# Writing an LSTM's gate biases into PSUM by TensorE, and a new order of the loads, splits and first products ahead of sweep 0

### What does this kernel compute?

```python
def lstm_forward(x, h0, Wx, Wh, b):          # x (8, 512, 256), h0 (8, 256), Wx and Wh (256, 1024), b (1024)
    xW = jnp.einsum('ntd,dg->ntg', x, Wx) + b
    c0 = jnp.zeros_like(h0)
    def step(carry, xw_t):
        prev_h, prev_c = carry
        a = xw_t + prev_h @ Wh
        i, f, o = sigmoid(a[:, :256]), sigmoid(a[:, 256:512]), sigmoid(a[:, 512:768])
        g = jnp.tanh(a[:, 768:])
        next_c = f * prev_c + i * g
        next_h = o * jnp.tanh(next_c)
        return ((next_h, next_c), next_h)
    (_, _), hs = jax.lax.scan(step, (h0, c0), jnp.swapaxes(xW, 0, 1))
    return jnp.swapaxes(hs, 0, 1)
# result: x + lstm_forward(x, h0, Wx, Wh, b), float32
```

### What was edited?

TensorE now writes the biases: b is loaded twice into b_rows (rows 0 to 7 and 32 to 39), VectorE splits it into a high and a low fp16 part (b_parts), GpSimd builds b_chosen with a one in the two rows of each bias, and one product with start=True writes a bank of Z. All bias writes of VectorE and ScalarE, and TensorE's clearing and filling products, go. The Wx pieces of ScalarE's queue are issued ahead of x's second block; Wh is issued without waiting for Wx. TensorE multiplies the first 128 rows of Wx (k = 0) into both units of block 0 as soon as they are split, and the other 128 rows later. On VectorE three of the four pieces of wx_low stand ahead of sweep 0, between the splits of k = 0 and k = 1; the fourth stands after turn 6, and x_low of block 1 after turn 4. On ScalarE the two copies of x's second block (x_high, xT) move into the first turns of sweep 0. The end gets eight more guard columns, one for each bias row.

```diff
     wh_half = sb("wh_half", [P, C, GATES * HID], F16)
 
-    b_rows = sb("b_rows", [GATES * C + C, P])
+    SECOND = 32
+    b_rows = sb("b_rows", [SECOND + GATES * C, P])
+    b_high = sb("b_high", [SECOND + GATES * C, P], F16)
+    b_parts = sb("b_parts", [SECOND + GATES * C, P], F16)
...
+    def pe_start_z(b, c, half):
+
+        gate = O if half else I
+        chosen = b_chosen[:, :].rearrange("p (g c x) -> p g c x", c=C, x=1)[:, gate:gate + 2, c, :]
+        nc.tensor.matmul(bank(b, c, half).rearrange("p (g t) -> p g t", g=2), b_parts[:, :],
+                         chosen.to_broadcast([SECOND + GATES * C, 2, W]), start=True, stop=True,
+                         skip_group_check=True)
+
+    def pe_first_products(pe, b, c, k, ready=None):
+        pe.wait_ge(x_high_made, b + 1)
+        for g in ORDER:
+            pe.wait_ge(wx_high_made[OG if g in (G, O) else IF], k + 1)
+            mm = nc.tensor.matmul(z_of(b, c, g), gate_w(wx_parts[0], k, g, c), x_parts[0][b][:, k, :],
+                                  start=False, stop=True, skip_group_check=True)
+            if ready is not None and g in BANK_ENDS:
+                mm.then_inc(ready, 1)
...
-            pe.wait_ge(wx_low_made, (m - 2) * KD)
+            pe.wait_ge(wx_low_made, m)
...
-    def act_start_z(act, b, c, gs, both=True):
-        if both:
-            act.wait_ge(z_cleared, UNITS.index((b, c)) + 1)
-        for g in gs:
-            at = g * C + c
-            nc.scalar.activation(z_of(b, c, g), zeros[:, :], ACT.Identity,
-                                 bias=bT[:, at:at + 1]).then_inc(z_started[b][c], 1)
...
-    def dve_start_z(dve, b, c, gs, both=True):
-        if both:
-            dve.wait_ge(z_cleared, UNITS.index((b, c)) + 1)
-        for g in gs:
-            at = g * C + c
-            nc.vector.tensor_scalar(out=z_of(b, c, g), in0=zeros[:, :], scalar1=bT[:, at:at + 1], scalar2=None,
-                                    op0=ALU.add).then_inc(z_started[b][c], 1)
+    def dve_b_parts(dve):
+
+        second = slice(SECOND, SECOND + GATES * C)
+        dve.wait_ge(b_in, 48)
+        dve.wait_ge(b_parts_zeroed, 1)
+        nc.vector.tensor_scalar(out=b_high[second, :], in0=b_rows[second, :], scalar1=UP, scalar2=None,
+                                op0=ALU.mult).then_inc(b_high_made, 1)
+        nc.vector.tensor_scalar(out=b_parts[0:GATES * C, :], in0=b_rows[0:GATES * C, :], scalar1=UP, scalar2=None,
+                                op0=ALU.mult).then_inc(b_parts_made, 1)
+        dve.wait_ge(b_high_made, 1)
+        nc.vector.scalar_tensor_tensor(out=b_parts[second, :], in0=b_rows[second, :], scalar=UP, in1=b_high[second, :],
+                                       op0=ALU.mult, op1=ALU.subtract).then_inc(b_parts_made, 1)
 
     def dve_product(dve, s, m, b, c, cheap, by_tanh):
...
-        dve.wait_ge(wx_high_made[half], KD)
+        dve.wait_ge(wx_high_made[half], k + 1)
...
@@ -684,7 +712,6 @@
                 load_wx(sp, OG, k)
 
             for k in range(C):
-                sp.wait_ge(wx_in[OG][KD - 1], 16)
                 load_wh(sp, k)
 
             sp_y(sp, main)
...
+            nc.gpsimd.memset(b_parts[:, :], 0.0).then_inc(b_parts_zeroed, 1)
+            pool.wait_ge(ident_made, 1)
+            nc.gpsimd.tensor_tensor(b_chosen[:, :], ident[0:SECOND + GATES * C, 0:GATES * C],
+                                    ident[0:SECOND + GATES * C, SECOND:SECOND + GATES * C],
+                                    ALU.add).then_inc(b_chosen_made, 1)
+            nc.gpsimd.memset(nothing[:, :], 0.0).then_inc(nothing_made, 1)
             nc.gpsimd.memset(zeros[:, :], 0.0).then_inc(zeros_made, 1)
-
...
         def _(act):
-            act.dma_start(b_rows[0:GATES * C, :], b_in_dram.rearrange("(r n) -> r n", n=P)).then_inc(b_in, 16)
-            act.dma_start(b_rows[GATES * C:, :], h0.rearrange("(r n) -> r n", n=P)).then_inc(b_in, 16)
-            load_x(act, 1)
+            for first in (0, SECOND):
+                act.dma_start(b_rows[first:first + GATES * C, :],
+                              b_in_dram.rearrange("(r n) -> r n", n=P)).then_inc(b_in, 16)
+            act.dma_start(h0_rows[:, :], h0.rearrange("(r n) -> r n", n=P)).then_inc(b_in, 16)
             for k in range(KD):
                 load_wx(act, IF, k)
+            load_x(act, 1)
 
             nc.scalar.activation(spare[:, :], nc.const_aps.tensor(0.0, [P, 1], F32), ACT.Sigmoid)
             act_x_high(act, 0)
             act_xT(act, 0)
-            act.wait_ge(bT_copied, 1)
-            act.wait_ge(zeros_made, 1)
-            act_start_z(act, *UNITS[2], [G, O, I, F])
-
-            act.wait_ge(z_started[1][1], 1)
-            act_start_z(act, *UNITS[-1], [F], False)
-            act_x_high(act, 1)
-            act_xT(act, 1)
...
+                if now == turns[0]:
+                    act_x_high(act, 1)
                 if now:
                     m, b, c = now
                     act_tanh_cell(act, main, m, b, c, m < CHEAP, m >= BY_TANH)
...
                 if following == turns[1]:
-                    act_start_z(act, *UNITS[-1], [G, O])
+                    act_xT(act, 1)
...
         def _(dve):
+            dve_b_parts(dve)
             dve.wait_ge(bT_made, 1)
             nc.vector.tensor_scalar(out=bT[:, :], in0=BT_BANK[:, 0:GATES * C], scalar1=UP, scalar2=None,
                                     op0=ALU.mult).then_inc(bT_copied, 1)
             nc.vector.tensor_copy(h0T[:, :], BT_BANK[:, GATES * C:GATES * C + C]).then_inc(h0_copied, 1)
-            dve.wait_ge(bT_copied, 1)
-            dve.wait_ge(zeros_made, 1)
-            for b, c in UNITS[:2]:
-                dve_start_z(dve, b, c, [G, O, I, F])
-            dve.wait_ge(half_cleared, 1)
-            dve_start_z(dve, *UNITS[-1], [I], False)
+            dve_b_squares(dve)
+            dve_h0_square(dve)
             for half in (OG, IF):
-                for k in range(KD):
-                    dve_wx_high(dve, half, k)
+                dve_wx_high(dve, half, 0)
             dve_x_low(dve, 0)
-            dve_x_low(dve, 1)
+            for half in (OG, IF):
+                dve_wx_low(dve, half, 0)
+            for half in (OG, IF):
+                dve_wx_high(dve, half, 1)
+            dve_wx_low(dve, OG, 1)
...
-                if now in turns[4:12:2]:
-                    dve_wx_low(dve, OG if m == 1 else IF, b)
+                if now == turns[4]:
+                    dve_x_low(dve, 1)
+                if now == turns[6]:
+                    dve_wx_low(dve, IF, 1)
...
-            pe.wait_ge(nothing_made, 1)
+            pe.wait_ge(ident_made, 1)
+            pe_transpose_x(pe, 0)
+            pe.wait_ge(b_in, 48)
+            nc.tensor.transpose(BT_BANK[:, 0:GATES * C], b_rows[0:GATES * C, :], ident[0:GATES * C, 0:GATES * C])
+            nc.tensor.transpose(BT_BANK[:, GATES * C:GATES * C + C], h0_rows[:, :],
+                                ident[0:C, 0:C]).then_inc(bT_made, 1)
+            pe.wait_ge(b_chosen_made, 1)
+            pe.wait_ge(b_parts_made, 2)
             for b, c in UNITS[:-1]:
-                pe_clear_z(pe, b, c, z_cleared)
-
-            pe.wait_ge(ident_made, 1)
-            pe.wait_ge(b_in, 32)
-            nc.tensor.transpose(BT_BANK[:, 0:GATES * C + C], b_rows[:, :],
-                                ident[0:GATES * C + C, 0:GATES * C + C]).then_inc(bT_made, 1)
-            pe_transpose_x(pe, 0)
+                for half in (OG, IF):
+                    pe_start_z(b, c, half)
             pe.wait_ge(bT_copied, 1)
             pe.wait_ge(h0_copied, 1)
-            pe.wait_ge(zeros_made, 1)
-            pe_clear_z(pe, *UNITS[-1], half_cleared, [0])
-            pe.wait_ge(x_high_made, 1)
-            pe.wait_ge(xT_copied, 1)
-            for _ in range(WARM):
-                pe_zeros(XT_BANK[:, 0:W])
+            pe_start_z(*UNITS[-1], IF)
+            for c in range(C):
+                pe_first_products(pe, 0, c, 0)
+            for c in range(C):
+                pe_first_products(pe, 0, c, 1, main.z_ready[0][c])
             pe_transpose_x(pe, 1)
-            for b, c in UNITS:
-                if (b, c) == UNITS[2]:
-                    pe.wait_ge(x_high_made, BLOCKS)
-                    pe.wait_ge(xT_copied, BLOCKS)
-                    pe_clear_z(pe, *UNITS[-1], z_cleared, [1])
-                pe.wait_ge(x_high_made, b + 1)
-                pe.wait_ge(z_started[b][c], GATES)
-                for g in ORDER:
-                    if g in (G, I):
-                        pe.wait_ge(wx_high_made[OG if g == G else IF], KD)
-                    for k in range(KD):
-                        mm = nc.tensor.matmul(z_of(b, c, g), gate_w(wx_parts[0], k, g, c), x_parts[0][b][:, k, :],
-                                              start=False, stop=True, skip_group_check=True)
-                    if g in BANK_ENDS:
-                        mm.then_inc(main.z_ready[b][c], 1)
-
-                for _ in range(FILL[UNITS.index((b, c))]):
```

(53 more changed lines are left out.)

### What did one profiled run look like?

How to read it: one execution, slowest core, us unless ns; L and a number is a source line. 1 busy time by engine, 2 the same in 40 slices (tenths; PEclk the granted TensorE clock), 3 DMA queues, 4 the chain that set the end, 5 groups by cost and what they waited for, 6 DMA issues and landing times.

```text
span 107.5 us, 2014 instructions; the slowest of 8 cores (106.8 to 107.5 us)
## 1 busy us (share of the span) xinstructions
PE 86.0 (80%) x665; PEld 61.6 (57%) x665; DVE 98.7 (92%) x248; ACT 89.7 (83%) x225; POOL 4.1 (4%) x29
## 2 busy tenths in 40 slices
PE   5978984888988898888978889868878896669960
PEld 2453753655766576655766668545665684355750
DVE  0498699999999999999999999999999999998992
ACT  0696896988988798888999898989899999999830
POOL 7340000000000000000000000000000000000000
PEclk9999999999999999999999999999999999999999
DMA  2979200000000000000000000000000000000050
GB/s 80 244 251 294 108 0 0 9 3 0 0 0 0 0 6 0 0 0 0 0 6 0 3 0 0 0 0 6 0 3 0 0 0 0 6 0 0 0 166 32
DMA packets 1742, 3.27 MB, mean 30 GB/s; under 512 B 186, under 2 KB 708, under 8 KB 1732
## 3 DMA queue, kind: packets, MB, share of 16 engines
q1 hardware_dynamic: 1280, 2.36, 6.9%
q10 hardware_dynamic: 452, 0.79, 2.3%
HBM read 2.63 MB, written 0.52 MB: 29 GB/s over the span
## 4 chain that ended last, share of the span: by engine, by line
DVE 55%; ACT 19%; issue 11%; DMA 6%; PE 4%; ACTq 2%; DVEq 0%
DVE cell L505 21%; DVE product L493 8%; DVE H_int L517 7%; DMA wx<-Wx 6%; ACT gates L424 5%; ACT tanh_cell L445 4%; DVE H L521 4%; ACT gates L421 3%; ACT forget L440 2%; PE Z L966 2%; DVE delta L546 2%; DVE delta L533 2%; ACT gates L430 2%; PE Z L299 2%; DVE low_change L585 1%
## 5 line engine op out<-in xcount | busy, mean ns | idle before, releaser
L299 PE MATMUL Z<-delta,wh_round 128*128 128x256 f16 x352 | 46.2, 274 | 12.8 <-DVE delta L546 3.9
L299 PEld LDWEIGHTS Z<-delta,wh_round 128*128 128x128 f16 x352 | 31.4, 98 | 26.2 <-DVE delta L533 8.1
L421 ACT ACTIVATE gates<-Z 128x256 f32<-128x256 f32 (+1 forms) x52 | 19.9, 382 | 2.0 <-PE Z L299 1.4
L427 ACT ACTIVATE gates<-Z 128x512 f16<-128x512 f32 x24 | 14.4, 600 | 0.9 <-PE Z L966 0.9
L505 DVE TENSOR_TENSOR_SCAN cell<-gates,cell,product 128x256 f32<-128x256 f16 (+1 forms) x20 | 14.9, 744 | 0.1
L445 ACT ACTIVATE tanh<-cell 128x256 f16<-128x256 f32 x24 | 10.0, 419 | 5.2 <-DVE cell L505 4.2
L493 DVE TENSOR_TENSOR product<-gates 128x256 f16<-128x256 f16 (+1 forms) x40 | 13.5, 338 | 0.8 <-ACT gates L427 0.7
L505 DVE TENSOR_TENSOR_SCAN cell<-gates,product 128x256 f32<-128x256 f16 (+1 forms) x20 | 13.7, 683 | 0.1
L430 ACT ACTIVATE gates<-Z 128x768 f32<-128x768 f32 x16 | 13.0, 812 | 0.0
L445 ACT ACTIVATE tanh_cell<-cell 128x256 f32<-128x256 f32 x28 | 11.7, 420 | 1.5 <-DVE cell L505 1.3
L517 DVE SCALAR_TENSOR_TENSOR H_int<-gates,tanh 128x256 int16<-128x256 f16 x24 | 9.8, 408 | 0.0
(11 more groups left out here) (95 smaller groups left out, 123.4 us busy)
## 6 DMA issues: line engine op xcount, KB each, us to landing
wh<-Wh SPq DMA_DIRECT2D x2, 512.0 KB, 4.3
wx<-Wx SPq DMA_DIRECT2D x2, 256.0 KB, 4.6
wx<-Wx ACTq DMA_DIRECT2D x2, 256.0 KB, 6.9
x_rows<-x SPq DMA_DIRECT2D x1, 256.0 KB, 2.8
x_rows<-x ACTq DMA_DIRECT2D x1, 256.0 KB, 5.3
out<-y_rows SPq DMA_DIRECT2D x1, 256.0 KB, 2.9
out<-y_rows SPq DMA_DIRECT2D x2, 128.0 KB, 2.0
b_rows<-b ACTq DMA_DIRECT2D x1, 4.0 KB
```

The costliest lines, as they stand in the source:

```text
L299: mm = nc.tensor.matmul(z_of(b, target, g), gate_w(w, k, g, target), moved, start=False, stop=True, skip_group_check=True)
L421: nc.scalar.activation(gate_of(tiles, b, c, G), z_of(b, c, G), ACT.Tanh, scale=DOWN).then_inc(s.gate_done[b][c], 1)
L427: nc.scalar.activation(gate_of(tiles, b, c, I, 2), z_of(b, c, I, 2), ACT.Sigmoid, scale=DOWN).then_inc(s.gate_done[b][c], 1)
```

### How long did it take before?

| | us |
|---|---|
| median of 3 runs | 109.94 (109.69 to 109.97) |
| time of the profiled execution | 109.35 |
| its span, first to last instruction, slowest core | 107.5 (cores 106.8 to 107.5) |
| busy in the span | DVE 98.7, ACT 89.7, PE 86.0, POOL 4.1 |
| landing after issue (median) | x block 0 2.8, x block 1 5.3, Wx on SyncE's queue 4.6, Wx on ScalarE's queue 6.9, Wh 4.3 |

### Faster or slower?

Slower: a run takes 3.2% more time than it did.

| | before | changed |
|---|---|---|
| median, us (6 runs each) | 109.86 | 113.63 |
| ratio to before, 95% interval | | 1.0325 (1.0294 to 1.0356) |
| profiled execution, us | 109.35 | 113.37 |
| its slowest core's span, us | 107.5 (core 3) | 111.5 (core 1) |

The change made the kernel 3.2% slower. All ratios in this document compare fast executions alone; of the kernel with early splits (experiment 3) three of ten, at 112.2 to 112.7 us, count as slow and are left out, of each other variant at most one.

A forecast was written before the change was run, and what follows sets the result against it. Wx's arrival was taken to bound the time up to sweep 0's first product, and VectorE, hardly ever waiting, from there. Terms -0.5 + 0.2 - 0.8 = -1.1 us took 109.94 to 108.8 us, range 107.8 to 109.7.

The forecast's parts named there:

- the Wx pieces land 1.5 us earlier, so the first product starts 0.5 us earlier: Before sweep 0: ScalarE's Wx pieces, ahead of x's second block, land some 1.5 us earlier; first product 0.3 to 0.7 us earlier.
- the strongest way to a slower kernel: Unheld Wh shares DMA engines, ScalarE stands at x_high, sweep 0 starts 1.5 us late: about 110.5 us; chance of slower 0.08.
- VectorE has room for three pieces of wx_low: Ahead of sweep 0: removing VectorE's nine bias writes (3.58 us) makes room for three wx_low pieces of 0.68 us each.
- The term that was mis-sized: sweep 0: In sweep 0: ScalarE's copies of x block 1, near 0.60 us each, replace two bias writes; 0.2 us lost.
- The term that was missed: the end: At the kernel's end: eight more guard columns cost nothing visible.
- Two operations fewer on VectorE in sweeps 1 and 2: In sweeps 1 and 2: each removed operation gives about 0.4 us, ScalarE becoming the limit; together 0.8 us.
- The other two places: Inside sweeps 1 and 2: two places keep an operation of the same length, with no gain counted.

The follow-up runs named there:

- experiment 3: Changed kernel with Wh held again, x_low and one wx_low piece moved into VectorE's wait for ScalarE's Wx pieces, another wx_low into turn 8: 111.03 us, ratio 1.006.

### Why was the prediction wrong?

**The main cause.** Wh, the large matrix on SyncE's queue, was no longer held until the Wx pieces of that queue had landed. Its 1 MB then moved beside the pieces of ScalarE's queue, which sweep 0 needs: on the slowest core the last piece was split at 13.16 us in place of 9.46, and VectorE's first product of sweep 0 (of the gates) started 3.27 us later. Taking only this wait away from the kernel before cost 3.7 us (113.51 against 109.82 us, ratio 1.036); the whole change cost 3.8 us (ratio 1.0325). With only the wait put back into the changed kernel the time was 111.69 us and the ratio 1.018, so about half of the loss stayed: VectorE's new order (below) had hidden behind the late piece. The Trainium skill says the same of queues ("DMA: Bandwidth & Descriptors", section "Issuing engines are not separate DMA queues"): transfers started by different engines run on the same 16 DMA engines and interleave. By that rule an early Wh takes time from the Wx pieces; the trace agrees, with 9.2 us from issue to landing of ScalarE's pieces in place of 6.9.

**The step that failed: the Wx pieces land 1.5 us earlier, so the first product starts 0.5 us earlier.** It counted the place in ScalarE's queue and left out the megabyte on SyncE's. Being ahead of x's second block did not make up for Wh: the third piece, the first on ScalarE's queue, was split at 9.77 us (8.82 before), the fourth at 13.16 us (9.46). Nor was that place worth 1.5 us when Wh was held: with the wait put back the two pieces landed at 8.30 and 8.93 us (median of eight cores) in place of 8.66 and 9.29, so 0.36 us earlier. The prediction named this very mechanism as the strongest way to a slower kernel, but had sweep 0 start 1.5 us late where it was 3.3 us, and gave slower a chance of 0.08.

**The step that failed next: VectorE has room for three pieces of wx_low.** The room existed only while VectorE waited for data. With Wh held again, VectorE stood idle for 2.45 us until the third Wx piece came, but x_low and two wx_low stood behind that piece in its fixed list and ran from 8.88 to 10.69 us on the slowest core, ahead of the two splits of rows k = 1, which then needed no wait. The first product started at 12.3 to 13.6 us, in the kernel before at 11.1 to 11.7 us. With the splits moved forward as well, and one wx_low moved into turn 8, the ratio fell from 1.018 to 1.006 (these two were not timed side by side). The moved wx_low cost 0.46 us in the sweeps (turns 8 to 12 in 6.38 us, not 5.92), and TensorE's own list came next: on one core VectorE had split all pieces by 9.56 us, while TensorE wrote biases until 9.7 us (seven products in 3.14 us), and VectorE waited 2.86 us for its first gates.

**The term that was mis-sized: sweep 0.** The prediction allowed 0.2 us for ScalarE's copies of x block 1 in sweep 0; the stretches up to turn 4 grew by 1.30 us on the slowest core. On cores of the changed kernel whose TensorE was at its faster pace the stretch from the first scan to turn 2 was 4.44 us, only 0.06 us longer than on the slowest core before (4.38 us) and 0.18 us longer than the median of eight cores before (4.26 us), so this cost was sized rightly. But six of eight cores had TensorE's 32 products of x and Wx at 399 to 415 ns each, not at 290 to 335 ns as before, and needed 5.2 us, five of them also 0.2 to 0.8 us more to turn 4. With the wait put back only two of eight cores were that slow. There, eight such products took 1.89 us on a slow core and 1.05 us on a fast one; less the length of the last one (0.42 and 0.27 us) the starts lie 0.21 and 0.11 us apart for 256 columns, which fits the levels of 1.2 and 2.4 GHz, though the granted clock in the profile's rows is 1.00 in both. With five products added into TensorE's gaps (Wh held) all eight cores reached the faster pace, none needed over 4.43 us, and the ratio was 1.009 in place of 1.018 (not timed side by side). That the slow pace costs time is shown; that the gaps cause it is not, as six of eight cores were fast without the added products. The Trainium skill says of this clock ("TensorE: Matmul & The Clock Gate", section "What's actually happening") that "the default state is throttled, and activity releases the throttle"; the rows agree as far as each core of each run begins with starts 0.21 us apart and later has them 0.11 us apart. When the pace rises is another matter: with Wh held until all of Wx had landed, three of eight cores had no idle time on TensorE from 8.5, 9.1 and 10.0 us on and were slow until 17.1, 17.4 and 18.5 us.

**The term that was missed: the end.** Eight more guard columns were said to cost nothing visible. VectorE's idle time ahead of the comparison with the limits grew from 0.23 to 0.65 us, on the slowest core and in every profile of a kernel that kept the new guards; the kernel before without its hold kept 0.23 us. The comparison also gained a sixth semaphore wait, and the stretch from turn 50 to the end grew by 0.45 us. That this wait is the cause was not tried.

**What was right.** Two operations fewer on VectorE in sweeps 1 and 2 were forecast to give 0.8 us, with ScalarE becoming the limit. From turn 8 to turn 12 every core took 5.92 us in place of 6.86, a gain of 0.94 us, and the tanh there no longer waited for VectorE. The other two places, in turns 4 to 8, where one operation replaced another, gave nothing (6.79 us both times).

The sum for the slowest cores: +3.28 to the first scan, +0.81 and +0.49 in turns 0 to 4, -0.94 in turns 8 to 12, -0.07 after them, +0.45 at the end, together +4.0 us, the difference of the spans (111.5 and 107.5 us). With only the wait put back the same terms are +1.29, +0.81, +0.33, -0.94, -0.07 and +0.45, together +1.9 us (109.4 and 107.5 us).

**What stays open.** No run with Wh held was faster than the kernel before. Moving three bias products behind the transposes of x's second block changed nothing measurable (ratio 1.009), nor did holding Wh until all of Wx had landed (1.009); with that hold one core waited 0.83 us for Wh. With the longest hold the last split of Wx still started between 8.7 and 10.7 us depending on the core, and b, loaded twice, had landed with h0 at 4.4 to 6.3 us, where the same data reached VectorE transposed by 4.5 us before. What keeps a core's TensorE slow is not settled either. Whether the doubled load of b or the place of the Wx pieces ahead of x's second block spreads these landings was not tried.

### What carries over to other kernels?

A wait that holds back a large load is a priority: before removing it, list what else is in flight on any queue and which piece the first compute step needs. Work may fill an engine's idle time only if it stands ahead of the data that ends the wait, not between two pieces that have landed. Count the gain of an earlier start on the slowest core, since every landing has a spread, and read the pace of TensorE's first products on every core, not on one.

### What did the hardware show beyond that?

In the first 20 us the granted clock in the profile's rows did not tell TensorE's pace. The same program held TensorE at two paces on different cores in one execution: 415 or 343 ns for each of its products of x and Wx, with spans of 111.5 and 109.4 us (core 1 and core 3 of the changed kernel), while the mean granted clock read 0.993 and 0.992:

```profile
core 1: 111.5 us, clock 0.993
...
core 3: 109.4 us, clock 0.992
```

The spans of these two cores differ by 2.1 us: 0.88 us by the first scan (15.25 against 14.37), the rest, 0.75 and 0.49 us, in turns 0 to 4. The kernel before is no exception: these products too start 0.21 us apart at first, and 0.11 us apart only from 9.8 to 12.3 us on, depending on the core, while the granted clock of the slowest core reads 1.00 in each of these stretches.
